# Low halves of transposed tiles made from an SBUF copy by POOL instead of from PSUM by DVE, in two steps of a cross attention

### What does this kernel compute?

```python
Q = (x @ W_qkv.T)[..., :D]
scores = coef * einsum('bsd,bnd->bsn', Q, ctx)
thr = top_k(scores, 54)[0][..., -1:]
att = softmax(where(scores < thr, -inf, scores))
x = layernorm(x + einsum('bsn,bnd->bsd', att, ctx) @ W_o.T)
```

### Which lines change?

In the two full steps b = 0 and b = 1, a transposed tile (`aT` and `x2` of batches 0 and 1, `xT` of batches 1 and 2; 24 tiles in all) is moved from its bank to SBUF by ScalarE, scaled. This signals the bank drained. ScalarE then makes the high half from the SBUF copy, and POOL the low half. VectorE skips these tiles. Each kind has two SBUF places in turn; ScalarE waits for POOL's low half of two tiles earlier before it fills one again. POOL takes its halves in the order of ScalarE's list in these steps. The products `sc` and `out` wait for POOL's signal where they waited for VectorE's.

```diff
+MOVED = {"xT": (1, 2), "aT": (0, 1), "x2": (0, 1)}
...
+        def moved(b, u):
+            return (b - MOVED[u[0]][0]) * 4 + (u[1] + 1 + FREE)
+        def wait_halves(eng, b, u):
+            if b in MOVED[u[0]]:
+                eng.wait_ge(b_low[u[0]], moved(b, u))
+            else:
+                eng.wait_ge(b_drained[u[0]], upto(b, u))
+        def moved_to(u):
+            k, t = u
+            return {"xT": xsum[:, t % 2], "aT": xsum[:, 2 + t % 2], "x2": s2_own[:, t % 2]}[k]
...
             def cross(seq, nxt):          # POOL
                 for k, t in seq:
+                    if k in MOVED:
+                        own = nxt if k in B_NEXT else nxt - 1
+                        pool.wait_ge(b_hi[k], count(own, (k, t)))
+                        high, low = ...
+                        nc.gpsimd.tensor_tensor(low, moved_to((k, t)).rearrange("p (t n) -> p t n", n=P), high, ALU.subtract)\
+                            .then_inc(b_low[k], 1)
+                        continue
...
-            cross(B_BODY_POOL, 1)
-            cross(B_BODY_POOL, 2)
+            halves = [u for u in B_BODY_ACT if u[0] in COPIED or u[0] in MOVED]
+            cross(halves, 1)
+            cross(halves, 2)
...
                     elif k == "sc":       # PE
-                        pe.wait_ge(b_drained["xT"], upto(own, ("xT", t)))
+                        wait_halves(pe, own, ("xT", t))
...
                     elif k == "out":
-                        pe.wait_ge(b_drained["aT"], upto(own, ("aT", t)))
+                        wait_halves(pe, own, ("aT", t))
...
                         scale = {"wo": SW, "xT": SX, "aT": SP, "x2": SX}[k]      # ACT
+                        if k in MOVED and own in MOVED[k]:
+                            if moved(own, u) - 2 > FREE:
+                                act.wait_ge(b_low[k], moved(own, u) - 2)
+                            scaled(moved_to(u).rearrange("p (t n) -> p t n", n=P), src, scale).then_inc(b_drained[k], 1)
+                            act.wait_ge(b_drained[k], upto(own, u))
+                            src, scale = moved_to(u).rearrange("p (t n) -> p t n", n=P), 1.0
                         scaled(dst, src, scale).then_inc(b_hi[k], 1)
...
                     own = nxt if k in B_NEXT else b      # DVE
+                    if k in MOVED and own in MOVED[k]:
+                        continue
```

More of the change, by code:

```diff
@@ L439, in decoder @@
         b_hi = {k: sem(f"b_{k}_hi") for k in B_BANK}
-        b_low = {k: sem(f"b_{k}_low") for k in COPIED}
+        b_low = {k: sem(f"b_{k}_low") for k in (*COPIED, *MOVED)}
         b_drained = {k: sem(f"b_{k}_drained") for k in B_BANK}
@@ L732, in _ @@
                     [d[k] for d in (a_ready, a_drained) for k in A_PER] + [d[k] for d in (b_ready, b_drained) for k in B_BANK] + \
-                    [b_low[k] for k in COPIED]:
+                    [b_low[k] for k in (*COPIED, *MOVED)]:
                 pool.sem_inc(s, FREE)
@@ L795, in cross @@
                 for k, t in seq:
+                    if k in MOVED:
+                        own = nxt if k in B_NEXT else nxt - 1
+                        pool.wait_ge(b_hi[k], count(own, (k, t)))
+                        high, low = ({"xT": lambda: x1T[:, t % 2, h], "aT": lambda: attT[:, t % 2, h],
+                                      "x2": lambda: x_blocks(own, h, slice(t * P, (t + 1) * P))}[k]() for h in range(2))
+                        nc.gpsimd.tensor_tensor(low, moved_to((k, t)).rearrange("p (t n) -> p t n", n=P), high, ALU.subtract)\
+                            .then_inc(b_low[k], 1)
+                        continue
                     dst = {"cT": cxT, "A": kq, "CW": cw}[k]
@@ L804, in differences @@
             def differences(p, k):
-                pool.wait_ge(b_drained["x2"], upto(2 * p + 1, ("x2", TT - 1)))
+                wait_halves(pool, 2 * p + 1, ("x2", TT - 1))
                 done = 2 * p + k
@@ L1124, in _ @@
                 pe.wait_ge(b_drained[k], upto(B - 1, (k, 3)))
+            wait_halves(pe, 1, ("x2", 3))
             pe.wait_ge(wr_step, 2)
```

### What does the profiler show before the change?

One profiled execution on the slowest core, in us unless ns is written; L12 is line 12 of the kernel. 1 busy time (PEld: TensorE's weight loads), 2 busy tenths in 40 slices (PEclk: granted clock), 3 DMA queues, 4 the chain that ended last, 5 costly groups with the idle time before them and its releaser, 6 DMA issues.

```text
span 1658.4 us, 27698 instructions
## 1 busy us (share of the span) xinstructions
PE 1472.2 (89%) x10404; PEld 902.0 (54%) x10404; DVE 1192.4 (72%) x2027; ACT 908.1 (55%) x1463; POOL 776.3 (47%) x685
## 2 busy tenths in 40 slices
PE   6798878887778889587999999999999999999984
PEld 2366656576634444242555665566556665666553
DVE  3776796978359999948866776766676677667757
ACT  3367675665545544455465556545655565556542
POOL 3744351721223214868554465446644564556412
PEclk9989997997599999778999999999999999999997
DMA  9500010003010210210000100110010001001002
GB/s 291 201 26 2 28 52 29 26 16 114 27 51 26 77 52 1 64 64 13 26 26 26 39 26 26 33 32 26 26 39 26 26 26 39 26 26 39 1 1 102
DMA packets 68149, 74.68 MB, mean 45 GB/s; under 512 B 9009, under 2 KB 46513, under 8 KB 66993
## 3 DMA queue, kind: packets, MB, share of 16 engines
q1 hardware_dynamic: 67440, 68.68, 12.8%
q10 hardware_dynamic: 576, 4.19, 0.7%
HBM read 49.66 MB, written 10.49 MB: 36 GB/s over the span
## 4 chain that ended last, share of the span: by engine, by line
PE 67%; DVE 15%; issue 9%; ACT 5%; POOL 2%; SPq 1%; DMA 0%; DVEq 0%; ACTq 0%; POOLq 0%
PE banks L1145 49%; PE banks L902 7%; PE banks L1009 2%; DVE nmf L1527 2%; PE banks L993 2%; PE banks L972 2%; PE banks L956 1%; ACT pf L1235 1%; DVE top L1651 1%; DVE wk L1647 1%; DVE attf L1658 1%; PE banks L974 1%; PE banks L995 1%; PE banks L1100 1%; ACT kcT L1186 1%
## 5 line engine op out<-in xcount | busy, mean ns | idle before, releaser
L1145 PE MATMUL banks<-xc,w 128*128 128x512 f16 x2688 | 591.9, 383 | 18.1 <-ACT banks L1186 15.1
L1145 PEld LDWEIGHTS banks<-xc,w 128*128 128x128 f16 x2688 | 264.5, 99 | 340.0 <-ACT banks L1186 20.3
L1145 PE MATMUL banks<-wd,mid 128*128 128x256 f16 x2688 | 298.1, 273 | 5.7 <-ACT banks L1186 3.1
L1145 PEld LDWEIGHTS banks<-wd,mid 128*128 128x128 f16 x2688 | 263.5, 98 | 41.3 <-ACT banks L1186 3.4
L879 POOL TENSOR_TENSOR mid<-m,mid 128x512 f16<-128x512 f32 x64 | 75.1, 1173 | 319.6 <-ACT mid L1186 319.6
L1186 ACT ACTIVATE banks<-banks 128x512 f32<-128x512 f32 x192 | 108.6, 578 | 192.7 <-PE banks L1145 192.7
L879 POOL TENSOR_TENSOR mid<-msum,mid 128x512 f16<-128x512 f32 x128 | 185.9, 1471 | 2.6 <-ACT mid L1186 2.6
L1474 DVE SCALAR_TENSOR_TENSOR w<-stage,w 128x512 f16<-128x512 f32 (+1 forms) x56 | 61.4, 1135 | 106.1 <-ACT w L1186 106.1
L1186 ACT ACTIVATE mid<-msum 128x512 f16<-128x512 f32 x128 | 81.0, 633 | 84.5 <-DVE msum L1832 28.2
L1527 DVE TENSOR_REDUCE nmf<-banks 128x1 f32<-128x512 f32 (+3 forms) x256 | 107.2, 480 | 21.8 <-PE banks L974 21.2
L779 POOL TENSOR_TENSOR plo<-pf,phi 128x1280 f16<-128x1280 f32 x24 | 63.2, 2640 | 118.1 <-ACT phi L1186 117.7
(11 more groups left out here) (256 smaller groups left out, 2987.5 us busy)
## 6 DMA issues: line engine op xcount, KB each, us to landing
stage<-w_fold SPq DMA_DIRECT2D x24, 256.0 KB, 3.0
stage<-in_Wg SPq DMA_DIRECT2D x24, 256.0 KB, 3.1
stage<-in_Wu SPq DMA_DIRECT2D x24, 256.0 KB, 3.1
stage<-in_Wd SPq DMA_DIRECT2D x24, 256.0 KB, 2.8
vcat<-vnext SPq DMA_DIRECT2D x8, 528.0 KB, 3.4
x_in<-in_x SPq DMA_DIRECT2D x4, 1024.0 KB, 6.5
x_res<-in_x SPq DMA_DIRECT2D x4, 1024.0 KB, 5.6
c_raw<-in_ctx SPq DMA_DIRECT2D x4, 1024.0 KB, 5.6
```

The lines of the kernel that those rows point to most:

```text
L1145: mm = nc.tensor.matmul(out, l(x, i), r(y, i), start=start and i == 0 and j == 0, stop=stop and i == k - 1 and j == 2, skip_group_check=True)
```

### How long did it take before?

| what | value |
|---|---|
| time, median of 3 runs (lowest to highest) | 1669.37 us (1660.25 to 1671.63) |
| the profiled execution's own time | 1660.18 us |
| its span | 1658.4 us |
| busy in the span: PE / DVE / ACT / POOL | 1472.2 / 1192.4 / 908.1 / 776.3 us |
| busy from 480 to 560 us: PE / DVE / ACT / POOL | 71.12 / 69.82 / 38.11 / 18.98 us |
| busy from 560 to 640 us: PE / DVE / ACT / POOL | 71.22 / 76.86 / 39.51 / 22.25 us |
| granted TensorE clock, 480 to 560 and 560 to 640 us | 1.00 and 0.94 |
| first maximum of the second pair, steps 0 and 1 (DVE L1640) | at 506.60 and 563.92 us |

### What was predicted before the run?

VectorE was taken to pace the two changed steps, busy 76.86 of 80 us. Savings of 6.2 + 4 less 1.5, about 9 us, from 1669.4 us gave a forecast of 1660 us, range 1649 to 1670 us.

### Did it help?

The edit saved 0.51% of the run time.

The kernel takes 1658.66 us (median of 11 runs, 1650.8 to 1661.67 us) against 1668.0 us before, measured again beside it (11 runs, 1659.6 to 1674.32 us). The ratio is 0.9949 with a 95% interval of 0.9928 to 0.9970: faster by 0.3 to 0.7%, some 8.5 us.

A forecast was written before the change was run, and what follows sets the result against it.

The forecast's parts named there:

- the rivals: Two ways the change ends slower, hand-over waits or POOL stretching VectorE's work, giving about 1676 us; no chance of their own.
- The line behind the selection: End of each step: four x2 halves and the first attention half queue on VectorE, 3.1 us; 6.2 us saved over two.
- ScalarE's late scores: ScalarE copies the last scores after x2's extra passes; next selection waits 0.5 to 1 us a step, 1.5 us lost.
- The seven halves where TensorE has the chain: Other low halves, 4.3 us a step, where the chain runs through TensorE; about 2 us a step saved, together 4 us.
- The rival's first half: Hand-over waited for at six attention and xT products after a selection: 12 waits of 1.8 us against 14.8 us saved.
- the 14.8 us saved: Upper limit from VectorE: 24 low halves, twelve in each changed step, at 0.62 us each.
- Its second half: POOL's subtractions stretch VectorE's work in the changed steps; ends slower, about 1676 us, no size or chance of its own.

### Why it became faster, and by no more than that

The main cause is that VectorE's queue, which paced the two changed steps, became shorter. The 24 low halves are no longer on it; it is busy 13.50 us less between the first maximum of the cross attention and the router (218.98 to 205.48 us), and that stretch, in one profiled execution of each kernel, became 8.02 us shorter (236.60 to 228.58 us), with the kernel 0.3 to 0.7% faster. Shown by putting the time back: with 24 maxima of about the same length on VectorE at the old places, and everything else as in the change, the stretch was 235.18 us and the time 0.9989 of before, so 6.6 of the 8.0 us went. That the banks are emptied sooner, which that kernel kept, was not taken apart; the rest of the saving leaves it some 2 us at most, by an estimate from parts of the traces.

The prediction gave 1660 us, 9.4 us below the 1669.4 us that it started from, by terms of 6.2 us + 4 us - 1.5 us, about 9 us. The time, 1658.66 us against 1668.0 us, lies close to it, and the mechanism is the one it named. That it came so close is in part luck: single runs of either kernel spread by 11 to 15 us, 0.48 us of the gain lie in the batches that the change doesn't touch (-0.75 us where an operation was held up before and no longer is, +0.27 us at the end), and of the steps some were sized wrong or stood among the rivals alone. The parts below are measured between rounds of maxima (the selections of the best scores on VectorE), and 4.48 + 3.06 + 0.48 = 8.02 us.

- **The line behind the selection and ScalarE's late scores, 6.2 us - 1.5 us, came to 4.48 us.** The prediction let the four low halves of x2 and the attention half behind them, 3.1 us at the end of each of two steps, come through, less what the next selection would wait for ScalarE. Measured, the first attention half, at the start of step 0, gave 1.25 us, the end of step 0 gave 2.61 us and that of step 1 gave 0.62 us; at the end of step 1 the attention half is that of batch 2, which stays on VectorE.
- **ScalarE's lateness was sized about right, but most of it came at another operation.** At the end of step 0 the second maximum waited 0.25 us for the last scores. At the end of step 1 ScalarE came to the last scores 1.8 us before VectorE's next maximum, against 4.8 us in the kernel before, and to the high half of the next attention tile only behind them; VectorE waited 1.27 us for that half. Together these are 1.52 us, and the 4.48 us are what was left after them.
- **What the sum left out is that the operation which forms the attention weights (`attf`, on VectorE, with two SBUF operands) got slower at the end of both steps**: the pair of them by 0.48 and 0.55 us. The prediction had this among its rivals only, as below.
- **The seven halves where TensorE has the chain, 4 us, came to 3.06 us** (1.73 and 1.33 us). The step is sound: of 4.3 us a step most returns as waits. In step 0 they are 0.53, 0.87 and 0.68 us for the products of the attention weights and the context (`out`), and VectorE waits for ScalarE's rstd (the layer norm's factor) 1.88 us instead of 1.31 us. With three of the four `out` products of each step cut to a third of their matmuls the waits for them, 4.2 us in both steps, were gone, though 2.4 us came back as waits for scores, and the stretch was 1.76 us shorter.
- **The rival's first half, that the longer hand-over is waited for at each product, was not seen.** With POOL's subtraction left out for 14 of the 16 tiles that products wait for, the stretch was 229.45 us and no shorter. In that execution TensorE's granted clock was 0.51 for 3.4 us, which made one run of products 1.64 us longer; without that the stretch would be some 227.8 us, by an estimate, still only 0.8 us less. The rival was also priced too high: 1.8 us are the rounding and POOL's subtraction together, but VectorE's own half, 0.62 us, falls away, so a hand-over is some 1.2 us longer, and twelve of them, 14 us, would have used up the 14.8 us saved and no more.
- **Its second half, that POOL's work stretches VectorE's, is real, though small in the sum.** An `attf` takes 0.73 us with POOL idle and 1.63 us when POOL's subtractions run against it; the 16 of them rose from 17.35 to 18.21 us. It bears on what moving x2 is worth, and here the prediction was wrong, as it gave x2 the larger part of its sum: alone x2 brought 3.72 us, behind the other two nothing that can be seen. With only the attention and input tiles moved, the stretch was 228.44 us against 228.58 us with x2 moved as well. There the pair of `attf` at the end of step 0 took 0.73 and 0.74 us, with x2 moved 1.27 and 1.63 us; and ScalarE, with a pass less for each x2 tile, came 0.77 us earlier to the first attention tile of step 1, and TensorE's 48 products that prepare the next batch (`A`) began 0.76 us earlier, both counted from the first maximum. Which of the two weighs more stays open.

So of the 14.8 us that the prediction called the most that could go, 0.9 us went to longer `attf` and 5.48 us to more idle time on VectorE; the other 8.4 us are the gain of 8.02 us, as near as the time of one half is known. Most of that idle time is TensorE's pace: in step 0 the 48 products `A` begin 25.6 us after the first maximum in both kernels, and now the transposes and the `out` products follow them without a gap, so VectorE arrives early and waits.

### What carries over to other kernels?

Where one engine's queue paces a stretch, what is taken off it counts only until the next chain is as long; list what would end each wait next and stop the sum there. Read the gain of a small change between two fixed instructions of the trace, as busy time removed less idle time added, when the time of whole runs spreads by more than the gain. Parts of a change that bring something alone need not add up: try each without the others before keeping all. And when work is moved to two other engines, look at what stands next in their lists: here ScalarE's extra passes came ahead of the scores and the attention tile that VectorE needed next.

### What did the runs show of the hardware?

VectorE and POOL take turns when both read two operands from SBUF, and the one that comes first is not slowed before it is done. With the change, POOL's subtraction that began at 566.27 us took its usual 1.16 us, and an `attf` that began at 566.71 us, in its midst, took 1.27 us. The next `attf`, begun at 567.90 us, took 1.63 us while POOL's next two subtractions took 3.14 us together; alone they take 0.73 us and 2 x 1.16 us. Operations of VectorE that read one operand from a bank did not take part: four x2 halves took 2.47 us with a POOL subtraction of 1.16 us in their midst (568.22 us), the same as before. Nor did the maxima, which read one operand: 24 of them took 15.3 us, while 24 operations with two SBUF operands at the same places took 24.2 us. The Trainium skill, "SBUF — State Buffer", sections "SBUF: two separate sides" and "Who interferes with whom", states it as an exclusive lock on a port pair that VectorE shares with GpSimd, taken by a VectorE instruction with two SBUF inputs and held for the whole instruction. These traces agree in both directions: `attf` waits for POOL, and POOL for `attf`. So a low half that is subtracted from a bank on VectorE is free of this, and the same half made on POOL from SBUF is a new competitor for whatever VectorE does with two SBUF operands at that time.
